# New static orders for the units of four interleaved streams in a fused graph, attention and MLP kernel

**Profile.** How to read it: one execution, slowest core, us unless ns; L and a number is a source line. 1 busy time by engine, 2 the same in 40 slices (tenths; PEclk the granted TensorE clock), 3 DMA queues, 4 the chain that set the end, 5 groups by cost and what they waited for, 6 DMA issues and landing times.

```text
span 586.3 us, 21390 instructions
## 1 busy us (share of the span) xinstructions
PE 503.9 (86%) x9126; PEld 359.8 (61%) x9126; DVE 468.8 (80%) x1149; ACT 383.5 (65%) x632; POOL 340.4 (58%) x375
## 2 busy tenths in 40 slices
PE   4978896789899798878999997868989998987997
PEld 1555564557677476545766766655657876755585
DVE  5688999789877659989856869989897678799861
ACT  5785755457666799654758976254578578784752
POOL 4888766453545855757537656366353668763340
PEclk9999997789699799888999999688789999999899
DMA  8805241130323324742412242421031444323030
GB/s 290 309 26 148 62 122 32 45 90 6 101 68 102 85 81 126 167 114 49 124 55 62 73 113 72 105 60 23 22 95 41 106 108 138 100 78 88 11 108 36
DMA packets 40397, 53.38 MB, mean 91 GB/s; under 512 B 5872, under 2 KB 31216, under 8 KB 40304
## 3 DMA queue, kind: packets, MB, share of 16 engines
q1 hardware_dynamic: 39840, 51.14, 31.0%
q10 hardware_dynamic: 432, 0.88, 0.4%
q0 software_dynamic: 32, 0.01, 0.3%
HBM read 39.68 MB, written 2.88 MB: 73 GB/s over the span
## 4 chain that ended last, share of the span: by engine, by line
PE 43%; DVE 31%; ACT 9%; issue 7%; POOL 7%; DMA 1%; ACTq 0%; DVEq 0%; POOLq 0%
PE work L1124 9%; PE work L1114 9%; DVE prob L901 6%; PE work L1051 4%; PE work L1078 3%; DVE stats L925 3%; PE work L1058 3%; PE work L1014 2%; DVE work L946 2%; DVE mx L893 2%; PE work L1090 2%; DVE prob L886 2%; PE work L1022 2%; DVE x L949 2%; POOL xm L666 2%
## 5 line engine op out<-in xcount | busy, mean ns | idle before, releaser
L764 ACT ACTIVATE xn<-x,nmr,rstd 128x128 f32<-128x128 f32 x192 | 79.0, 484 | 47.6 <-POOL nmr L659 47.5
L1114 PE MATMUL work<-xm,w_layer 128*128 128x256 f32 (+1 forms) x240 | 95.6, 526 | 8.9 <-POOL xm L666 8.0
L666 POOL TENSOR_TENSOR xm<-turned_in,mod 128x256 f32<-128x256 f32 x96 | 57.5, 620 | 70.0 <-DVE turned_in L940 70.0
L1124 PEld LDWEIGHTS work<-w_layer,prob 128*128 128x128 f32 x704 | 81.9, 192 | 11.6 <-ACT prob L769 7.8
L1124 PE MATMUL work<-w_layer,prob 128*128 128x128 f32 x704 | 85.6, 278 | 2.1 <-ACT prob L769 1.9
L755 ACT ACTIVATE prob<-prob 128x640 f32<-128x640 f32 (+1 forms) x64 | 57.0, 897 | 43.1 <-POOL prob L649 32.2
L657 POOL TENSOR_TENSOR rstd<-veps,neg_half 128x4 f32<-128x4 f32 x48 | 48.8, 1016 | 55.2 <-DVE veps L932 55.1
L769 ACT ACTIVATE prob<-work,first 128x512 f32<-128x512 f32 x88 | 59.1, 687 | 33.1 <-PE work L1114 32.6
L901 DVE STREAM_TRANSPOSE prob<-prob 128x1024 f32<-128x1024 f32 x64 | 77.7, 1229 | 3.2 <-ACT prob L755 3.2
L946 DVE TENSOR_TENSOR work<-work,keys_gate 128x512 f32<-128x512 f32 x48 | 33.4, 696 | 54.3 <-PE work L1124 44.0
L1078 PEld LDWEIGHTS work<-vbd,prob 128*32 128x32 f32 x4096 | 46.9, 118 | 34.4 <-issue 20.6
(11 more groups left out here) (135 smaller groups left out, 977.6 us busy)
## 6 DMA issues: line engine op xcount, KB each, us to landing
keys_gate<-gates SPq DMA_DIRECT2D x192, 128.0 KB, 3.2
vbd<-v_ev SPq DMA_DIRECT2D x128, 72.0 KB, 2.5
keys_gate<-in_adj SPq DMA_DIRECT2D x8, 704.0 KB, 7.9
turned_in<-in_x_tok SPq DMA_DIRECT2D x8, 256.0 KB, 2.9
out_x<-x SPq DMA_DIRECT2D x8, 256.0 KB, 2.1
turned_in<-in_x_feat SPq DMA_DIRECT2D x7, 256.0 KB, 3.2
w_layer<-in_weights SPq DMA_DIRECT2D x2, 768.0 KB, 13.1
prob<-in_modw SPq DMA_DIRECT2D x1, 768.0 KB, 11.0
```

The source lines that it names most:

```text
L666: pool.tensor_tensor(turned_out[:, ts], as_seqs(xm0[s][:])[:, ts], shift[:, ts].unsqueeze(3).broadcast_to([P, T // 2, BT, S]), ALU.add).th ...
L764: act.activation(xn[s][:, t], x[s][:, t], ACT.Identity, scale=rstd[s][:, t:t + 1], bias=nmr[s][:, t:t + 1]).then_inc(xn_ready[s], 1)
L1114: last = pe.matmul(bank(s, f"h{j}.{u}")[:, at], w[UP[j]][:, 0, u * D:(u + 1) * D], xm[s][:, at], start=True, stop=True)
L1124: last = pe.matmul(bank(s, f"y{a}")[:, t * D:(t + 1) * D], hT[s][u][:, t * P:(t + 1) * P], w[DOWN[a]][:, u], start=(u == 0 and t == 0), st ...
```

**Starting point.**

| | before |
|---|---|
| median of 3 runs | 582.96 us (581.28 to 583.39) |
| span of the profiled execution | 586.3 us |
| TensorE matmul busy | 503.9 us (86%) |
| VectorE busy | 468.8 us (80%) |
| ScalarE busy | 383.5 us (65%) |
| GpSimd busy | 340.4 us (58%) |
| DMA | 53.38 MB moved, mean 91 GB/s |
| chain that ended last, by engine | TensorE 43%, VectorE 31%, ScalarE 9%, issue 7%, GpSimd 7% |
| largest waits | GpSimd for VectorE 70.0 us (L666), ScalarE for GpSimd 47.5 us (L764), VectorE for TensorE 44.0 us (L946) |

**Reference program.**

```python
# layer 0, per direction d in (0, 1), 16 heads of 8, keys are the first 20 tokens
self_feat = concat(v, q) @ W_self.T + b_self
aff = einsum('bnhd,bmhd->bnhm', qh, kh) / sqrt(dh)
aff = where(cond_adj > 0, aff, NEG) + label_bias
output += einsum(softmax(aff) @ kv, Wout[d]) + bout
x = v + relu(output)
# layer 1: mod = silu(cond) @ Wada + bada, split in six
x = x + gt_a * (attention(LN(x) * (1 + sc_a) + sh_a, causal) @ Wproj + bproj)
x = x + gt_m * (gelu(LN(x) * (1 + sc_m) + sh_m) @ W1 ...) @ W2
# layer 2: two gated MLPs (hidden 128, hidden 256) on modulated LN(x)
# layer 3: as layer 1, attention without a mask, gates 0.1 * tanh(...)
```

**Patch.** The five strings are replaced by others of the same lengths and with the same number of each digit. Each engine executes the same instructions with the same waits on the same buffers, and within one stream in the same order; what differs is how the streams are interleaved on each engine. No string is left as it was.

```diff
--- before.py
+++ after.py
@@ -153,24 +153,24 @@
     return [next(turns[int(s)]) for s in merge]
 
 MERGE = {
-    "tensor": ("001104041240420102044002033020123032302122121211021021203103130213220023012011313230033020012032"
-               "133132113202222013130112311023200013102312320332301012103213202302010113123323021232131300131222"
-               "300201323202311213111031012023312312012333223132102303213013201321331032130132023202010123112010"
-               "001312033210132022031220311230110303002023123303332012022131032302010112313032302010123102313003"
-               "20203120101220301230132321011311333331"),
-    "vector": ("001014420102044020440330200322012011200212120221312312210310210011302312003233033213233113022101"
-               "321133021323002101233001230211223130203011020313002232102332211312001223113310312312033131332212"
-               "210133122002323231203121223110312303310112000210230023103311210310022110230331003203233203012201"
-               "32310022310123310031012331220320001203220011012331331133210331"),
-    "scalar": ("444444401044010442000442421032303222111102200131332300221201120330010023133210322212301211310200"
-               "130213232303102113020231201132033123213300123202021321311213010201313322213210313132000323331123"
-               "223002121101001302331021232202311011030200320333321022310230102131203310023210103312032010230100"
-               "23221311113333"),
-    "gpsimd": ("001012031020240320321201102200132103232121211103300333323022100112022001301233012210021132322311"
-               "311033003223203322011111233303312212101320230331212322123001101103003033321221100023223302001223"
-               "11023302103122031301013013133200022131133"),
-    "sync": ("000241032221110323013023120123012030212301312032130213120312321231031303021032102301230213021301"
-               "320132031"),
+    "tensor": ("100142020410104012104002402024021332002223213210132103210310011230323203102301231013322100202030"
+               "321313120132002212110331130231003221131303320222130012103212320310201101232323321320331001032021"
+               "312020223321323011121101132101332313021320132232321323021231030130131203202131323020013113102210"
+               "012023013131230222021300112130310303000231233233030202122113032003201211312033310200130231200123"
+               "02013032022110212331030321031133131331"),
+    "vector": ("100102140024401020102404241000332202302022120131232112120310102131030312003232323103233123210101"
+               "230113010332203233110031220121221330203001123102230203210323213200112213311303122301133311332210"
+               "122303121202202232132321013201311031312100033012203032103211310321200121030130033203233320011220"
+               "32301022301213310031102313202302002012002301211313331133213031"),
+    "scalar": ("444444040104141400200242041412022241333210200133312030212013023210020301123301320212230112311003"
+               "211033232213002113002231201213323132013030020213321223211120130110313233122210130313220033332112"
+               "200332121101001230313202212203311030000213123303312022130230012311203310023021031203102310223103"
+               "22010311333113"),
+    "gpsimd": ("010102100201230210223014203023102130212312131030303232130201023102001322101312302120210321323121"
+               "133003032232301203211111332303122311020132203232131221030311010320033132210132002310232031200223"
+               "11023032103121033101030323110202301231313"),
+    "sync": ("000211242012310233102330120103232102230120113230321031113203220131201203313203013210230130221300"
+               "312213301"),
 }
 ORDERS = {engine: order(engine, merge) for engine, merge in MERGE.items()}
```

**Forecast.** The prediction took TensorE, busy 503.9 of 586.3 us, to bound the kernel, though not alone. Its sum was 583.0 - 2.0 (opening) - 4.0 (recovered idle time) = 577.0 us, with a range of 564 to 590 us.

**Outcome.** Run time went up by 2.2%.

| | before | after |
|---|---|---|
| median of 4 runs | 583.17 us (581.28 to 583.51) | 595.25 us (592.98 to 596.84) |
| ratio, 95% interval | | 1.0216 [1.0171, 1.0262] |
| span of the profiled execution | 586.3 us | 593.5 us |
| TensorE idle in that span | 82.4 us | 90.3 us |
| mean granted clock | 0.927 | 0.916 |

What follows compares the result with a forecast made beforehand.

Steps and rivals of the forecast that it cites:

- The first part of the sum: Opening: one clear fewer ahead starts stream 0's first eviction, and the rest of stream 0, about 2.0 us earlier.
- The second part: Stretches from 73, 219 and 365 us: a tenth of TensorE's 39.5 us idle time is recovered, 4 us.
- The rival: Attention stretches from 292 and 438 us: TensorE held longer, idle more, clock lower; 592 us; slower by over 0.5%: 0.29.
- nothing would change at the end: End: both tables leave streams 1 and 3 closing with two down products, 7.38 us of solid TensorE work; no change.

**Why the prediction was wrong.**

The forecast was 577 us, a gain of 6 us out of shorter idle time of TensorE, with 564 to 590 us as its range. The kernel went from 583.2 to 595.25 us, a loss of 12.1 us.

**The main cause.** The main cause is the new order of the first quarter, which by itself is enough for the whole loss. It covers the units up to 145 us, which hold the setup, the graph attention of the first four chunks and the first causal scores. With the new order in that quarter alone and the old order behind it, the kernel took 594.87 us against 582.19 us (ratio 1.0247 [1.0147, 1.0347]), as much as the whole change. Counting TensorE's units by their duration at full clock, it reaches a fifth of its work at 149 us with the new strings and at 131.5 or 136.9 us with the old. Of these 12.3 to 17.7 us, 5.6 to 7.2 us are more idle time of TensorE, and the other 6.7 to 10.5 us are the same matmuls running longer, as time at half clock rose to 44.3 us from 17.0 or 6.8 us. That is about 0.25 to 0.28 us lost for one more microsecond at half clock. The Trainium skill, "TensorE: Matmul & The Clock Gate", section "Terms", puts the penalty at the half-clock time times one half; by it the 27.3 to 37.5 us more would cost 14 to 19 us, and the traces show about half of that.

The lag is not kept evenly. From this mark to the end the kernel after took 444.3 us and the kernel before 449.4 us; with the new order in the first quarter alone it was 443.7 us. By 219 us the traces of both kernels had done 3,295 matmuls, and then the new order fell back again, to 5,418 against 5,646 by 365 us. So the loss at the start is shown by the exchange of the first quarter, but in the whole change it is not the only difference in the path.

**It is not one bad place.** The new order up to 72 us alone cost 1.3%, that from 72 to 145 us alone 1.8%. Together that is more than the 2.5% of the whole quarter, and neither part is free. The longest new wait was 5.51 us of TensorE for VectorE, which subtracts the maxima of the scores ahead of the softmax, before the second causal score unit of stream 0. Taking that unit two places later cut the wait to 0.51 us, but the kernel stayed at 594.93 us: TensorE then waited 1.69, 0.54 and 2.90 us for other results. VectorE's maxima started 4.11 us after the first score matmuls of that stream in both traces (101.92 and 97.66 us), since it took a transpose and the statistics of other streams first; its order, which TensorE's string can't hasten, sets that wait. VectorE in turn had waited longer for TensorE: 6.8 us for the graph scores between 37 and 100 us, against 1.8 us with the old first quarter, and from 75 to 110 us it was busy for 27.8 us against 33.8 us. So each engine stood more often for the other. The Trainium skill, "PSUM — Partial Sum Buffer", section "Engine vs sequencer instructions", says that matmuls start and complete in program order. The traces agree: TensorE stood for 5.51 us before the score unit although the value projection of stream 3, four units behind it, could have run from 101.9 us on, when the eviction that it waits for (L723) had ended. Placed ahead, it did run first (at 97.68 us, with the score unit at 100.19 us).

**Step by step.**

- The first part of the sum, 2.0 us from one clear fewer ahead of stream 0's first eviction, was right as far as it was followed: the eviction started at 15.43 instead of 17.44 us. But the next link was not followed. The masked keys of stream 0 need the edge sum of VectorE (L868). It took 0.35 us at 19.35 us before, and 2.21 us from 20.13 us after, because the new string of GpSimd puts the edge product of stream 1 (L612, 19.23 to 22.19 us) beside it. It also started 0.8 us later. The masked keys started at 22.37 instead of 20.70 us. The gain of 2.0 us had become a loss of 1.7 us by then.
- The second part, 4 us as a tenth of the idle time of three stretches, had no row behind it, only the sum that could be gained. It is the step that failed. In those three stretches, from 73, 219 and 365 us, the idle time of TensorE went from 39.5 to 45.4 us instead of falling by 4 us, and over the span it rose by 7.9 us (82.4 to 90.3 us). The sum also had no term for the clock, which was 0.916 to 0.922 in the executions of the kernel after and 0.932 to 0.952 in 18 of the kernel before; the longer matmuls at half clock made over half of the lag at a fifth of the work. Idle time shows what an order could save, not that another order saves it.
- The rival had the mechanism, TensorE held longer in attention and a lower granted clock, but in the wrong place. It named the stretches from 292 and 438 us, which kept 68.45 and 69.66 us of busy time (70.23 and 69.61 before) and clocks of 0.97. The granted clock fell most, from 0.88 to 0.78, between 73 and 146 us. Its 592 us was near the result, yet 590 us was given as the upper bound of the range.
- That nothing would change at the end was right: the last two down products took 7.31 us after and 7.38 us before.
- The DMA queue was left out of the sum, though its string was replaced too. Gate loads were issued late by 177 us in sum (14 us before) and GpSimd's wait for them grew from 0.9 to 14.8 us. But they are not needed for the loss: the run with the new first quarter alone had 2.4 us of that wait and lost as much. With the queue's old order put back under the new orders of the other engines the kernel took 602.21 us, so nothing came back that way either.

**What stays open.** The parts don't add up. The new first quarter cost 2.5% and the new rest behind an old start 1.5% (ratio 1.0153 [1.0068, 1.0237]), together more than the 2.2% of the whole change. Behind the mark at a fifth of the work, the new order took 455.4 us behind the old first quarter and 444.3 us behind the new one, so what the rest costs depends on the state in which it starts. Mixed strings have joints that neither full order has, and the clock in the part after them changes too; the runs don't divide this. Whether the longer idle time brought the clock down, or other work patterns did, was not isolated either. From 75 to 150 us the granted clock was 0.77 in both the kernel after and the one with the new first quarter only, 0.84 with the score unit moved, and 0.89 and 0.92 with the old strings in that part; that goes with the order, but no run held the idle time fixed.

**What to carry to other kernels.**

With static orders on in-order engines, follow at least one stream through all engines up to the next join before counting a gain at one of them; an eviction that starts earlier is worth nothing if the next operand comes from an engine whose order also changed. Removing the longest wait of one engine may only shift it when the producer is the late one. The orders of all engines, the DMA queue's above all, are one object: swapping only the queue's string under the old compute strings took 651 us instead of 582 us, more than five times the loss of swapping all five. And cutting two orders at a common set of units, to run one up to there and the other behind, shows in a few runs which part is enough for a loss. The parts need not add up: here they cost 2.5% and 1.5%, and the whole 2.2%.

**What the runs showed of the hardware.**

- The same strings, run twice up to the same work, took 131.5 and 136.9 us with 6.8 and 17.0 us at half clock. The median of the kernel before moved between 578.5 and 583.2 us from one set of runs to the next, with single times from 575.9 to 587.7 us. A difference below 1% between orders needs several rounds side by side.
- The price of half clock differs by unit: 64 score matmuls (L1058) went from 1.13 to 1.94 us, 8 value projections (L1022) from 1.16 to 2.00 us, but 64 products with the values (L1078) only from 0.78 us to 1.17 us (2.34 us for 128).
- The new strings changed activation functions less often, 32 table loads of 1.28 us against 40, and ScalarE was busy for 12 us less (371.5 against 383.5 us). The kernel still was 12 us slower: ScalarE, busy 65% of the span before, was not what bound it.
- The edge sum, a small VectorE operation, lasted until about 0.15 us after the GpSimd operation beside it had ended, in both kernels: it (L868, 128x128) took 0.35 us where GpSimd was idle, but 2.21 us beside a multiplication of 2.96 us and 1.43 us beside a cast of 1.35 us in the kernel after, and 1.24 us beside a cast at 29.8 us in the kernel before. An order that puts the two side by side stretches VectorE's step, which no count of units shows.
